# Gated cross-attention block with a low-rank expert layer: the first three batches of a pipelined kernel in another order

### What is the reference?

```python
# block 1, with q = layernorm(x); 8 groups of 32 channels
t = einsum('oc,bcd->bod', Wt, ctx);  p = einsum('oc,bcd->bod', Wp, q);  g = einsum('oc,bcd->bod', Wg, ctx)
att = sum over the group of (p * g)                      # one number per batch and group
y = einsum('goi,bgid->bgod', Wz, att * t)                # per group
yn = (y - mean_group(y)) * rsqrt(var_group(y) + EPS)
x = x + tanh(g_xattn) * (yn * gn_w + gn_b + ctx)
# block 2, on h = layernorm(x), rows of 1024
logits = h @ W_router.T;  combine = normalised top 2 of softmax(logits), 8 experts
lora = einsum('ner,eor->no', einsum('nd,erd->ner', h, A_stack) * combine, B_stack) * 2
x = x + tanh(g_ffn) * (h @ W_base.T + b_base + lora)
```

### What does the change do?

The change gives the engines' lists another order for batches 0 to 2. The large weight's half (0, 0) is loaded ahead of batch 1's columns and of wg; batch 1's ctx tiles are loaded ahead of the half (0, 1), and its x tiles ahead of the chunks 1 and 2. ScalarE casts half (0, 0) ahead of the last copy of y, half (0, 1) behind batch 1's context sums, and the halves of chunk 1 behind the centrings and transposed copies. The low part of `w_m` moves from VectorE to GpSimd. TensorE waits for the chunks 1 and 2 in steps of two, puts batch 1's first transposes inside the last chunk of batch 0, takes `ctx_rows(2)` ahead of `next_gram(2)`, and `first_chunk(1, 1)` ahead of `sum_means(2)`.

```diff
--- before.py
+++ after.py
@@ -392,10 +392,10 @@
             def quarters(tile, h):
                 return tile[:, kh(h), :].rearrange("p (q k) c -> p q (k c)", q=2)
 
-            def load_cols(b):
+            def load_cols(b, halves=(0, 1)):
                 if not is_batch(b, 1):
                     sp.wait_ge(s_done, count(T, b, 0))
-                for h in range(2):
+                for h in halves:
                     sp.dma_start(quarters(cd_raw, h), half_of(ctx_cols, b, h)).then_inc(cd_loaded[h], 16)
                     sp.dma_start(quarters(xd_raw, h), half_of(x_cols, b, h)).then_inc(xd_loaded[h], 16)
 
@@ -420,19 +420,19 @@
             for t in range(T):
                 sp.dma_start(x_first[:, t, :], x_v[0][:, t, :]).then_inc(x_first_loaded[t], 16)
             sp.dma_start(w_p_raw[:, :, :], wp_t.rearrange("(t p) c -> p t c", p=P)).then_inc(wp_loaded, 16)
+            load_half(0, 0)
+            load_cols(1, (0,))
             sp.dma_start(w_g[:, :, :], wg.rearrange("(t p) c -> p t c", p=P)).then_inc(wg_loaded, 16)
             sp.dma_start(gn_wb[:, :, :], gn_cols).then_inc(gn_loaded, 16)
-            load_half(0, 0)
-            load_cols(1)
+            load_cols(1, (1,))
+            for t in range(T):
+                load_ctx(1, t)
             load_half(0, 1)
             for t in range(T):
-                load_ctx(1, t)
-            for h in range(2):
-                load_half(1, h)
-            for t in range(T):
                 load_x(1, t)
-            for h in range(2):
-                load_half(2, h)
+            for n in (1, 2):
+                for h in range(2):
+                    load_half(n, h)
             sp.dma_start(b_up_raw[:, :], b_stack_t).then_inc(up_loaded, 16)
             sp.dma_start(tf_bias[:, :], b_base.partition_broadcast(P)).then_inc(bias_loaded, 16)
 
@@ -516,11 +516,15 @@
             pool.wait_ge(consts_ready, 1)
             rstd_x(0)
             half_low(0, 0)
+            pool.wait_ge(wm_hi, 1)
+            nc.gpsimd.tensor_tensor(w_m[1][:, :, :], w_m_full[:, :, :], w_m[0][:, :, :].bitcast(F32),
+                                    ALU.subtract).then_inc(wm_ready, 1)
             half_low(0, 1, 1)
             rstd_group(0)
             half_low(0, 1, KH - 1, 1)
-            half_low(1, 0)
+            half_low(1, 0, 2)
             rstd_x(1)
+            half_low(1, 0, 2, 2)
             rstd_x1(0)
             half_low(1, 1)
             half_low(2, 0)
@@ -672,39 +676,39 @@
             act.wait_ge(m_done, 1)
             nc.scalar.activation(w_m_full[:, :, :], bank[0][:, :].rearrange("p (t c) -> p t c", t=T), ACT.Copy)\
                 .then_inc(wm_copied, 1)
-            act.wait_ge(small_loaded, 16)
-            nc.scalar.activation(tg[:, :], gates[:, :], ACT.Tanh).then_inc(tanh_done, 1)
             act.wait_ge(ident_ready, 1)
             for t in range(T):
                 ctx_sum(0, t, fin[:, :])
                 ctx_column(0, t)
+            act.wait_ge(small_loaded, 16)
+            nc.scalar.activation(tg[:, :], gates[:, :], ACT.Tanh).then_inc(tanh_done, 1)
             y_copy(0, 0)
             scale_s(0, 0)
+            y_copy(0, 1)
             scale_s(0, 1)
-            y_copy(0, 1)
+            y_copy(0, 2)
             half_high(0, 0)
-            y_copy(0, 2)
+            y_copy(0, 3)
             act.wait_ge(wm_copied, 1)
             nc.scalar.activation(w_m[0][:, :, :], w_m_full[:, :, :], ACT.Copy).then_inc(wm_hi, 1)
-            y_copy(0, 3)
-            half_high(0, 1)
             act.wait_ge(wp_loaded, 16)
             nc.scalar.activation(w_p[0][:, :, :], w_p_raw[:, :, :], ACT.Copy).then_inc(wp_hi, 1)
             for t in range(T):
                 ctx_sum(1, t, fin[:, :])
                 ctx_column(1, t)
+            half_high(0, 1)
             x1_center(0, 0)
-            half_high(1, 0)
             xt_high(0, 0)
             xt_high(0, 1)
             x1_center(0, 1)
-            half_high(1, 1)
+            half_high(1, 0)
             xt_high(0, 2)
             xt_high(0, 3)
+            half_high(1, 1)
+            scale_s(1, 0)
+            scale_s(1, 1)
             y_copy(1, 0)
             y_copy(1, 1)
-            scale_s(1, 0)
-            scale_s(1, 1)
             y_copy(1, 2)
             half_high(2, 0)
             y_copy(1, 3)
@@ -765,8 +769,8 @@
             finish(0, 0)
             for t in range(T):
                 ctx_column(2, t)
+            hct_high(0, 1)
             x1_center(1, 0)
-            hct_high(0, 1)
             x1_center(1, 1)
             xt_high(1, 0)
             xt_high(1, 1)
@@ -830,11 +834,10 @@
                 nc.vector.tensor_tensor(xd[1][:, kh(h), :], xd_raw[:, kh(h), :], xd[0][:, kh(h), :].bitcast(F32),
                                         ALU.subtract).then_inc(xd_lo_ready, 1)
 
-            def residual_early(b):
+            def residual_early(b, t):
                 dve.wait_ge(tf_bias_ready, 1)
-                for t in range(T):
-                    nc.vector.tensor_tensor(resid[:, t, :], x1[:, t, :], tf_bias[:, :], ALU.add)\
-                        .then_inc(resid_ready, 1)
+                nc.vector.tensor_tensor(resid[:, t, :], x1[:, t, :], tf_bias[:, :], ALU.add)\
+                    .then_inc(resid_ready, 1)
 
             def cd_low_early(b, h):
                 dve.wait_ge(cd_hi_ready, split_count(2, b, h + 1))
@@ -1016,27 +1019,26 @@
             for t in range(T):
                 x_stat(0, t)
                 x_scalars(0, t)
-            dve.wait_ge(tanh_done, 1)
-            sum_inputs(0, 0)
             x_shifts(0)
             center_s(0, 0)
             center_s(0, 1)
-            sum_inputs(0, 1)
-            for n in range(PAIRS):
-                y_stat(0, n)
+            y_stat(0, 0)
+            y_stat(0, 1)
+            dve.wait_ge(tanh_done, 1)
             dve.wait_ge(gn_loaded, 16)
             nc.vector.tensor_scalar(gn_tg[:, :, :], gn_wb[:, :, :], tg[:, 0:1], None, ALU.mult)\
                 .then_inc(gn_tg_ready, 1)
+            y_stat(0, 2)
             dve.wait_ge(wg_loaded, 16)
             att_sum(0, 0)
             att_sum(0, 1)
+            y_stat(0, 3)
             y_means(0)
             dve.wait_ge(gn_tg_ready, 1)
             group_means(0)
-            dve.wait_ge(wm_hi, 1)
-            nc.vector.tensor_tensor(w_m[1][:, :, :], w_m_full[:, :, :], w_m[0][:, :, :].bitcast(F32),
-                                    ALU.subtract).then_inc(wm_ready, 1)
+            sum_inputs(0, 0)
             group_var(0)
+            sum_inputs(0, 1)
             group_scalars(0)
             new_residual(0)
             xt_low(0, 0)
@@ -1060,19 +1062,24 @@
             gate(0, 0)
             group_means(1)
             sum_inputs(1, 1)
+            residual_early(0, 0)
             hct_low(0, 0)
             group_var(1)
             gate(0, 1)
-            residual_early(0)
+            residual_early(0, 1)
             group_scalars(1)
-            new_residual(1)
+            x1_sum(1, 0)
+            group_shift(1)
+            x1_stat(1, 0)
             hct_low(0, 1)
+            x1_sum(1, 1)
+            x1_stat(1, 1)
             xd_low(2, 0)
+            xt_low(1, 0)
+            xt_low(1, 1)
             xd_low(2, 1)
             cd_low_early(2, 0)
             cd_low_early(2, 1)
-            xt_low(1, 0)
-            xt_low(1, 1)
             for t in range(T):
                 x_stat(2, t)
                 x_scalars(2, t)
@@ -1158,9 +1165,9 @@
 
         @block.tensor
         def _(pe):
-            def product(dst, weights, w_at, moving, m_at, steps):
-
-                for k in range(steps):
+            def product(dst, weights, w_at, moving, m_at, steps, part=None):
+
+                for k in part or range(steps):
                     for a, c in PARTS:
                         last = nc.tensor.matmul(dst, w_at(weights[a], k), m_at(moving[c], k),
                                                 start=(k == 0 and (a, c) == PARTS[0]),
@@ -1252,9 +1259,9 @@
                                                    y0[:, t, k * P:(k + 1) * P], ident[:, :])
                     last.then_inc(xt_done, 1)
 
-            def ffn_chunk(b, t, dst, n):
+            def ffn_chunk(b, t, dst, n, part=None):
                 return product(dst, xt, lambda w, k: w[:, k, t * P:(t + 1) * P],
-                               w_ext[n], lambda v, k: v[:, k, :], KD)
+                               w_ext[n], lambda v, k: v[:, k, :], KD, part)
 
             def first_chunk(b, t):
                 pe.wait_ge(xt_lo_ready, count(NQ, b, 2 * t + 2))
@@ -1295,9 +1302,17 @@
                 if attention:
                     pe.wait_ge(y_copied, count(PAIRS, b + 1, PAIRS))
                 for n in (1, 2):
+                    dst = rest_bank[t][n - 1][:, 0:WIDTH[n]]
                     if t == 0 and is_batch(b, 0):
-                        pe.wait_ge(chunk_split[n], KD)
-                    ffn_chunk(b, t, rest_bank[t][n - 1][:, 0:WIDTH[n]], n)
```

(17 more changed lines are left out.)

### What did one profiled run look like?

How to read it: one execution, slowest core, us unless ns; L and a number is a source line. 1 busy time by engine, 2 the same in 40 slices (tenths; PEclk the granted TensorE clock), 3 DMA queues, 4 the chain that set the end, 5 groups by cost and what they waited for, 6 DMA issues and landing times.

```text
span 373.4 us, 6245 instructions
## 1 busy us (share of the span) xinstructions
PE 362.4 (97%) x2146; PEld 341.9 (92%) x2146; DVE 241.2 (65%) x723; ACT 170.4 (46%) x283; POOL 176.0 (47%) x113
## 2 busy tenths in 40 slices
PE   8989999979899999999999999999999999999996
PEld 7656889978799999999999989999999999999996
DVE  1387987995587667776576766766677765563401
ACT  1447968424645466435645259144564351044030
POOL 0055896059414854178523685048541782032510
PEclk9999999999999999999999999999999999999999
DMA  8999903314704181314603173131812110001102
GB/s 263 381 391 384 390 29 112 114 57 147 248 22 150 46 293 57 108 63 140 253 0 112 56 253 140 52 116 38 301 54 98 70 55 4 0 2 56 58 0 112
DMA packets 20866, 48.80 MB, mean 131 GB/s; under 512 B 2160, under 2 KB 6384, under 8 KB 20848
## 3 DMA queue, kind: packets, MB, share of 16 engines
q1 hardware_dynamic: 20528, 48.54, 36.8%
q10 hardware_dynamic: 320, 0.03, 0.1%
HBM read 40.18 MB, written 8.39 MB: 130 GB/s over the span
## 4 chain that ended last, share of the span: by engine, by line
PE 82%; DVE 7%; SPq 4%; DMA 3%; ACT 2%; issue 1%; POOL 0%; DVEq 0%
PE bank L1165 62%; PE bank L1175 9%; PE bank L1281 5%; PE bank L1251 3%; DMA w_ext_raw<-in_w_ext_t 3%; SPq L399 1%; DVE x L930 1%; DVE x_stats L936 1%; DVE resid L836 1%; ACT w_ext_hi L661 1%; PE bank L1221 1%; DVE xt_lo L950 1%; DVE cd_lo L841 1%; DVE xd_lo L830 1%; ACT y L621 1%
## 5 line engine op out<-in xcount | busy, mean ns | idle before, releaser
L1165 PE MATMUL bank<-w_ext_hi,xt_hi 128*128 128x384 f32 (+1 forms) x384 | 132.1, 344 | 2.4 <-DVE xt_lo L950 2.3
L1165 PE MATMUL bank<-w_ext_lo,xt_hi 128*128 128x384 f32 (+1 forms) x384 | 129.3, 337 | 0.0
L1165 PE MATMUL bank<-w_ext_hi,xt_lo 128*128 128x384 f32 (+1 forms) x384 | 129.2, 336 | 0.0
L1165 PEld LDWEIGHTS bank<-w_ext_hi,xt_hi 128*128 128x128 f32 x384 | 72.3, 188 | 3.5 <-DVE xt_lo L950 2.5
L1165 PEld LDWEIGHTS bank<-w_ext_hi,xt_lo 128*128 128x128 f32 x384 | 72.2, 188 | 0.4 <-issue 0.2
L1165 PEld LDWEIGHTS bank<-w_ext_lo,xt_hi 128*128 128x128 f32 x384 | 72.1, 188 | 0.0
L503 POOL TENSOR_TENSOR fin<-fin,resid 128x1024 f32<-128x1024 f32 x15 | 35.9, 2393 | 33.3 <-ACT fin L647 19.8
L647 ACT ACTIVATE fin<-bank,fin_shift,fin_scale 128x384 f32<-128x384 f32 (+1 forms) x45 | 25.4, 634 | 35.9 <-PE bank L1281 30.2
L480 POOL TENSOR_TENSOR cd_lo<-cd_raw,cd_hi 128x1024 fp32r<-128x1024 f32 x10 | 23.8, 2400 | 22.5 <-ACT cd_hi L591 22.5
L497 POOL TENSOR_TENSOR resid<-x,tf_bias 128x1024 f32<-128x1024 f32 x14 | 33.3, 2404 | 0.6
L621 ACT ACTIVATE y<-x,x_neg_mean 128x1024 f32<-128x1024 f32 x16 | 18.5, 1156 | 32.8 <-DVE x_var L943 32.1
(11 more groups left out here) (140 smaller groups left out, 694.4 us busy)
## 6 DMA issues: line engine op xcount, KB each, us to landing
out<-fin SPq DMA_DIRECT2D x15, 512.0 KB, 2.8
cd_raw<-in_ctx_cols SPq DMA_DIRECT2D x14, 512.0 KB, 6.7
xd_raw<-in_x_cols SPq DMA_DIRECT2D x14, 512.0 KB, 7.5
cs_raw<-in_ctx SPq DMA_DIRECT2D x14, 512.0 KB, 4.3
x_w<-in_x SPq DMA_DIRECT2D x14, 512.0 KB, 3.3
w_ext_raw<-in_w_ext_t SPq DMA_DIRECT2D x4, 768.0 KB, 13.4
w_ext_raw<-in_w_ext_t SPq DMA_DIRECT2D x2, 784.0 KB, 11.2
cd_first<-in_ctx_cols SPq DMA_DIRECT2D x4, 256.0 KB, 5.0
```

The lines of the kernel that those rows point to most:

```text
L1165: last = nc.tensor.matmul(dst, w_at(weights[a], k), m_at(moving[c], k), start=(k == 0 and (a, c) == PARTS[0]), stop=(k == steps - 1 and (a ...
```

### What were the times without the change?

| what | value |
|---|---|
| median of 3 runs (lowest to highest) | 377.32 us (376.17 to 378.21) |
| the profiled execution: its time, its span | 375.2 us, 373.4 us |
| busy over the span: TensorE / VectorE / ScalarE / GpSimd | 97% / 65% / 46% / 47% |
| 20 to 28 us: TensorE busy, moved by DMA | 6.19 of 8 us, 392 GB/s |
| 28 to 40 us: TensorE busy, moved by DMA | 11.64 of 12 us, 384 GB/s |
| 70 to 80 us: TensorE busy | 7.74 of 10 us |
| 90 to 100 us: TensorE busy | 8.09 of 10 us |
| 128 to 200 us: TensorE busy | 72.00 of 72 us |
| granted TensorE clock, all slices | 1.00 |

### What did the forecast say?

TensorE, busy 97% of the span, was taken to bound the kernel through its early stops. Losses of 3.5 less gains of 4.0 gave -0.5 us; with small early gains, -1 from 377.3: 376.2 us, range 373.2 to 378.6.

### Did it help?

Slower: a run takes 1.9% more time than it did.

The changed kernel takes 384.66 us (median of 4 runs, 383.30 to 385.29), the kernel before 377.29 us (4 runs, 376.17 to 378.21). The ratio is 1.0192 with a 95% interval of 1.0153 to 1.0231: 7.4 us slower. The two profiled executions differ by more, 382.7 against 373.4 us of span, because that of before was one of its shortest: its granted clock was 1.00 from end to end, and most other executions of that kernel have a mean of 0.991 to 0.995.

The account below looks back on a forecast made before the run.

Parts of the forecast that it names:

- its way to a slower end: GpSimd's later subtractions hold up the chunks of batch 0 by 3 us more than counted, giving 379.5 us.
- The two stops that go: TensorE's waits of 2.3 us for xt_lo (batch 1) and 2.2 us for the sum of means go: about 4.0 us.
- The early stops: TensorE's short stops between 20 and 28 us, 1.8 us in all, shrink but are not won.
- The late g_rstd: GpSimd, batch 0: g_rstd ends at about 33.8 instead of 31.2 us; the first chunk comes 2.2 us later.
- its 3.5: Sum of forecast losses in us: first chunk 2.2 later, x_rstd of batch 1 about 1.0, low part of b_up 0.3.
- x_rstd of batch 1: GpSimd: x_rstd stands behind two of the large weight's later subtractions and costs about 1.0 us more.
- b_up: GpSimd's subtractions end some 5 us later; the low part of b_up costs 0.3 us.

Follow-up runs that it names:

- both edits: Changed kernel with batch 2's context rows put back behind the gram and batch 0's g_rstd moved ahead of half (0, 1)'s first low part: 373.73 us, ratio 0.9926.

### Why was the prediction wrong?

The forecast was 376.2 us in a range of 373.2 to 378.6; measured were 384.66 us.

**The main cause, which the forecast left out: a moved wait, put at nothing.** The change also moves `ctx_rows(2)`, with its wait for batch 0's second tile to leave PSUM, from behind the gram of batch 2 to ahead of it. TensorE then stands still for 5.7 us, and the gram behind it takes 7.2 us instead of 5.8 at a lower granted clock. With the wait and the rows alone put back behind the gram the kernel took 377.6 us instead of 384.7: 7.0 us. The forecast's sum was "3.5 - 4.0 = -0.5 us" and had no term for this wait, and its way to a slower end was another one: late subtractions of GpSimd, at 379.5 us. That lies outside the forecast's own range, and 376.2 + 3 is 379.2. The trace before could have warned: in it the copy of that tile ended at 82.4 us and TensorE would have come to the wait at 81.1 us. That slack of minus 1.3 us had to be combined with the rest of the change, which brings TensorE forward (it no longer waits for xt_lo) and puts two xt_lo subtractions ahead of the splits on which the tile hangs. With the rows moved ahead in the kernel before, and nothing else, the stop was 1.1 us and the kernel took 377.11 us beside 377.35. In the changed kernel, with only batch 0's g_rstd moved to an earlier place on GpSimd, TensorE came to the wait 1.6 us earlier than there and the tile 3.0 us later, and the stop was 5.7 us. So the order of the rows costs 7.0 us only together with the rest of the change.

**The two stops that go.** The forecast took 4.0 us off, for xt_lo and the sum of means. The wait for xt_lo fell from 2.3 to 0.2 us, and the stop of 1.7 us in batch 2 went. So these two stops were read rightly, but for one slip: in the kernel before, xt_lo stood behind four operand splits, not three. With the rows put back and batch 0's g_rstd moved forward on GpSimd the kernel took 373.7 us, 3.6 us less than before. That number is close to the forecast's 4.0 by luck. In that kernel smaller stops came up elsewhere, 0.9 us for b_up_lo, 0.9 us behind the rows and 0.6 us for cs_lo, and the early one for row_sums grew from 0.5 to 1.4 us, so that all stops together fell by only 1.4 us, from 7.7 to 6.3. The rest goes with the clock: 9 of that kernel's 10 executions had a mean granted clock of 0.998 or more, and 9 of 31 of the kernel before, whose median in these 9 is 375.2 us and over all 377.35. But the saving on xt_lo was bound up with the main cause. Where the xt_lo subtractions were put back behind the splits (with g_rstd moved forward, the rows left ahead of the gram), TensorE stood 3.0 us for xt_lo and not at all at the context rows (the first chunk ahead of them ran at the lower clock and took 5.9 us instead of 4.6), and the kernel took 1.0026 of the old time, against 1.0082 with them in front. Getting one operand early made another late on the same engine.

**The early stops.** The forecast kept almost nothing of the gains between 20 and 28 us, and rightly: TensorE came to batch 0's transposes at 34.8 us instead of 36.2, and spent the 1.3 us waiting there.

**The late g_rstd.** GpSimd computes batch 0's g_rstd behind the first low part of the large weight's half (0, 1), which lands later. The forecast had that half 2.7 us later, g_rstd ending at 33.8 us and the transposes of batch 0 at about 39 us. The trace has 3.1 us, 34.2 us and 39.5 us, so mechanism and size of this delay held. With g_rstd moved ahead of that half's first low part the kernel took 380.2 us instead of 384.7, so this stop costs 4.5 us by itself. The forecast priced it at 2.2 us of its 3.5. Two things are missing in that. The clock had no term: behind the stop of 4.6 us the granted clock is 0.84 from 40 to 50 us, eight transposes took 1.77 us instead of 1.09, and the delay grew from 3.1 to 4.2 us by the sum of means of batch 1. And with g_rstd in time TensorE began the transposes at 35.4 us, 1.0 us earlier than before the change, a gain that the late g_rstd had eaten. Against these 5.2 us stands a new wait of 0.9 us for sn_early, which leaves 4.3 of the 4.5 us measured. The Trainium skill's page "TensorE: Matmul & The Clock Gate", section "What's actually happening", says that the clock is passed at half or full rate according to how busy the array has been, 1.2 or 2.4 GHz; by that rule, the trace agrees, as the first two groups of eight matmuls of the gram took 2.05 and 1.86 us just behind the long stop, and the third 1.11 us.

**x_rstd of batch 1.** The forecast charged 1.0 us because it stands behind two of the weight's subtractions. In the changed kernel it cost nothing, since TensorE was itself 4.2 us late by then; with the early stop mended a wait of 0.9 us appeared for sn_early, which is made from x_rstd, and with the casts of chunk 1 put back to their old place as well it was 0.3 us. The cost was real and hidden by the larger one.

**b_up.** Forecast 0.3 us, measured 0.9 us of waiting. With the early stop mended and the casts of chunk 1 put back to their old place that wait fell to 0.2 us. The trace of that kernel is 0.9 us ahead by the sum of means of batch 2; the medians, 380.21 us of 2 runs against 380.20 of 10, can't resolve as much. The stop at the context rows stayed at 5.7 us, since TensorE and the tile both came 0.8 us earlier.

Left open is what the moved rows alone cost the old kernel. Its trace shows a stop of 1.1 us and TensorE 0.8 us later by batch 2's sum of means; the times, 377.11 against 377.35 us, show no loss and exclude only one above 1.4 us.

### What carries over to other kernels?

Price every wait that a change moves, not only the work: for each semaphore, compare when it is given in the old trace with when its engine would now ask for it, and count what the same change does to both sides. Here a wait with 6.6 us of the engine's own work ahead of it was free, and the same wait without that work cost 7.0 us in the changed kernel and at most 1.4 us in the old one, where TensorE came to it later and the copy was earlier.

On an engine that several others hang on, look at what a call moved forward pushes back. Here xt_lo, brought forward on VectorE, saved 2.1 us of waiting and pushed cd_lo back by 1.8 us, and that came to TensorE through an add, a store and a buffer.

To a stop of TensorE as long as these add the slower matmuls behind it: here 1.1 us behind a stop of 4.6 us and 1.4 us in the gram behind one of 5.7 us.

Before a gain is put down to work or waits that went, compare executions at the same mean granted clock. Of the 3.6 us between the kernel before and the changed one with the context rows put back and batch 0's g_rstd moved forward, 1.4 us are fewer stops.

### What did the runs show of the hardware?

Whether and when the clock falls around the same stop varied from one execution to the next. In stretches of half a microsecond the granted clock is 1.00 or 0.50, the levels of 2.4 and 1.2 GHz, except in the stretch in which it changes. In the changed kernel it fell 0.3 us after the stop of 4.6 us had ended and was back at about 43.2 us. With only the context rows put back, the same stop (4.4 us) saw it fall at 37.8 us, 2 us before its end, and it was back only at 44.6 us; eight transposes took 1.97 us there, not 1.77.

Shorter stops did it in some executions and not in others. With the context rows ahead in the kernel before, the clock was at 0.50 from about 99.2 to 102.7 us, behind a stop of 1.7 us for row_sums; the profiled execution of the kernel before has the same stop and a clock of 1.00 throughout. Its other executions spread with the clock: of 31, the 9 with a mean granted clock of 0.998 or more have a median of 375.2 us, the 13 at 0.994 or 0.995 one of 377.4 us and the 9 at 0.991 one of 378.8 us. So the median over all, 377.35 us, stands 2.2 us above that of the executions at full clock. With both edits, where no stop is over 1.4 us, 9 of 10 executions are at 0.998 or more.

A tiny operation of GpSimd took three times as long when VectorE worked beside it. Timelines of GpSimd, the kernel before and then the changed one:

```profile
18.81 1.60 POOL L469 TENSOR_TENSOR x_rstd<-x_var,minus_half 128x1 f32<-128x1 f32 x1 [0.99 <-DVE x_var L812]
```

```profile
18.16 0.56 POOL L469 TENSOR_TENSOR x_rstd<-x_var,minus_half 128x1 f32<-128x1 f32 x1 [0.99 <-DVE x_var L816]
```

In the kernel before VectorE ran a scalar_tensor_tensor of 128 x 1024 from 18.70 to 19.98 us, with ctx and x, both in SBUF, as inputs; the x_rstd beside it ended 0.4 us after that. In the changed kernel that operation comes later and x_rstd takes 0.56 us. Batch 1's g_rstd shows it the other way round: 0.69 us in the kernel before and 1.68 us in the changed one, where VectorE's addition for resid runs beside it. The Trainium skill's page "SBUF — State Buffer", section "SBUF: two separate sides", says that a VectorE instruction with two SBUF inputs and a GpSimd instruction that reads SBUF exclude each other for a whole instruction; by that rule, the trace agrees for this pair: 1.60 against 0.56 us.
